# Windowed attention in halves of 64 queries, with the softmax denominators summed on TensorE

## The diff under test

Each tile's queries are scored in two halves of 64, each against its 128 keys, so that all weights of a tile are 8 blocks of 128 x 128 (instead of 128 x 192), and the scores fill two PSUM banks. The exponentials no longer accumulate sums. The weights are transposed unscaled, in two sets of four through one bank; a matmul with a matrix of ones sums them to the denominators, in the layout of the output; VectorE takes the reciprocal of the 128 x 512 denominators and multiplies the weighed values with it as they leave PSUM. `ra` gets two buffers; keys are rotated before queries; the copy of the transposed queries moves from VectorE to ScalarE, and that of the output from ScalarE to the multiplication on VectorE. GpSimd copies values into a second layout (`vw`, now 128 rows of all heads, in two copies). The start of the counters also moves from SyncE's to VectorE's program.

```diff
-KEYS = WIN + TILE
+KEYS = 2 * WIN
...
-        ra = carve(1 * NE, 2 * INNER)
+        ra = [carve(1 * NE, 2 * INNER), carve(4 * NE, 2 * INNER)]
...
-        vw = sb("vw", [WIN, 2, H // 2, DH])
+        vw = sb("vw", [P, 2, INNER])
...
-        pr = carve(6 * NE, H // 2, 2 * KEYS)
-        rsum = sb("rsum", [P, H])
-        rinv = sb("rinv", [P, H])
+        pr = carve(6 * NE, H, KEYS)
+        ones = sb("ones", [P, DH])
         pT = carve(3 * NE, H, TILE)
-        pTw = carve(4 * NE, H // 2, TILE)
         oT = carve(5 * NE + INNER, INNER // P, TILE)
...
-                    for h in range(j, H, 2):
-                        ins = A.activation(pr[:, h // 2, j * KEYS:(j + 1) * KEYS], scores_of(h), ACT.Exp,
-                                           bias=nmx[:, place(h):place(h) + 1], accum_out=rsum[:, place(h):place(h) + 1])
+                    act.wait_ge(pT_ps, 2 * t + (START + j - 1))
+                    for g in range(H // 2):
+                        o = 4 * j + g
+                        ins = A.activation(pr[:, o, :], scores_of(j)[:, g, :], ACT.Exp, bias=nmx[:, o:o + 1])
                     ins.then_inc(p_ready, 1)
...
-                    act.wait_ge(pT_ps, 3 * t + (START + 1))
-                    A.copy(pT[:, 0:H // 2, :], bank(0).rearrange("p (a b) -> p a b", b=TILE)).then_inc(pT_ready, 1)
-                    act.wait_ge(pT_ps, 3 * t + (START + 3))
-                    A.copy(pTw[:, :, :], bank(2).rearrange("p (a b) -> p a b", b=TILE)).then_inc(pTw_ready, 1)
-
-                def copy_oT(t):
-                    act.wait_ge(pv_ps, t + (START + 1))
-                    A.copy(oT[:, :, :], bank(6).rearrange("p (a b) -> p a b", a=INNER // P)).then_inc(oT_ready, 1)
+                    act.wait_ge(pT_ps, 2 * t + (START + 1))
+                    A.copy(pT[:, 0:H // 2, :], bank(2).rearrange("p (a b) -> p a b", b=TILE)).then_inc(pT_ready, 1)
+
+                def copy_qT(t):
+                    act.wait_ge(qT_ps, t + (START + 1))
+                    A.copy(qT[:, :, :], bank(3).rearrange("p (a b) -> p a b", a=H // 2)).then_inc(qT_ready, 1)
...
+                def turn_p(t, j):
+
+                    pe.wait_ge(p_ready, 2 * t + (START + j + 1))
+                    if j:
+                        pe.wait_ge(pT_ready, t + (START + 1))
+                    else:
+                        pe.wait_ge(den_ready, t + START)
+                    for g in range(H // 2):
+                        ins = nc.tensor.transpose(bank(2)[:, g * P:(g + 1) * P], pr[:, 4 * j + g, :], ident[:, :])
+                    ins.then_inc(pT_ps, 1)
 
                 def weigh_v(t, u):
 
                     pe.wait_ge(v2_ready, t + (START + 1))
-                    pe.wait_ge(vw_ready, t + START)
+                    pe.wait_ge(vw_ready, t + (START + 1))
+                    pe.wait_ge(vh_ready, t + START)
                     pe.wait_ge(zb_done, t + START)
                     pe.wait_ge(pT_ready, t + (START + 1))
                     pe.wait_ge(pTo_ready, t + (START + 1))
-                    for g in range(H // 2):
-                        for j in range(2):
-                            h = 2 * g + j
-                            add(bank(6)[DH * j:DH * j + DH, g * P:(g + 1) * P], v2[:, u, h * DH:(h + 1) * DH],
-                                pT[:, (H // 2) * j + g, :], start=(g == 0))
-                    pe.wait_ge(pTw_ready, t + (START + 1))
                     plain(pe)
                     for g in range(H // 2):
-                        for j in range(2):
-                            rows = slice(WIN * j, WIN * j + WIN)
-                            h = 2 * g + j
-                            before = v2[rows, 1 - u, h * DH:(h + 1) * DH] if j else vw[:, u, g, :]
-                            ins = add(bank(6)[DH * j:DH * j + DH, g * P:(g + 1) * P], before, pTw[rows, g, :])
-                    ins.then_inc(pv_ps, 1)
+                        for i, v in enumerate((vw, v2)):
+                            for j in range(2):
+                                h, o = 2 * g + j, g * P + WIN * i
+                                mm(bank(6)[DH * j:DH * j + DH, o:o + WIN], v[:, u, h * DH:(h + 1) * DH],
+                                   pT[:, 4 * j + g, WIN * i:WIN * i + WIN])
+
+                def denominators(t):
+
+                    for j in range(2):
+                        ins = mm(bank(2)[DH * j:DH * j + DH, :], ones[:, :], pT[:, 4 * j:4 * j + 4, :])
+                    ins.then_inc(den_ps, 1)
 
...
                 def attend(t, u, off, left):
+                    if left >= 2:
+                        squares_q(t + 2)
                     copy_pT(t)
                     if left == 0:
                         inv_stds((n5,))
                     if left >= 1:
                         copy_kT(t + 1, 1 - u)
+                        copy_qT(t + 1)
                     if left >= 2:
-                        squares(t + 2)
+                        squares_k(t + 2)
                     if left >= 1:
                         shifted_v(t + 1, off + TILE)
                         exps(t + 1, 0)
+                    if left >= 2:
+                        inv_norms(t + 2)
+                    if left >= 1:
                         exps(t + 1, 1)
-                    copy_oT(t)
                     if left >= 1:
                         copy_v(t + 1, 1 - u)
                     if left == 1:
                         squares_of((n5, n5 + 1))
-                    if left >= 2:
-                        inv_norms(t + 2)
                     if left >= 4:
                         shifted(t + 4, u, off + 4 * TILE)
...
                 def attend(t, u, off, left):
-                    turn_p(t)
+                    turn_p(t, 0)
+                    if left >= 1:
+                        turn_qk(t + 1, 1 - u)
+                    turn_p(t, 1)
                     if left == 0:
                         mean_squares(2 + l, range(0, 2))
                     if left >= 1:
-                        turn_qk(t + 1)
                         masks(t + 1, mask_bf)
                         scores(t + 1, 1 - u)
                     weigh_v(t, u)
+                    denominators(t)
                     if left >= 1:
                         project_v(t + 1, 1 - u)
...
-                    s = PS[:, 2 * j * CH:(2 * j + 2) * CH].rearrange("p (b c) -> p b c", c=CH)[:, :, 0:2 * KEYS]
-                    V.tensor_reduce(nmx[:, 4 * j:4 * j + 4].rearrange("p (b e) -> p b e", e=2),
-                                    s.rearrange("p b (e k) -> p b e k", k=KEYS), AX_X, ALU.max,
-                                    negate=True).then_inc(max_ready, 1)
+                    V.tensor_reduce(nmx[:, 4 * j:4 * j + 4], scores_of(j), AX_X, ALU.max, negate=True).then_inc(max_ready, 1)
 
                 def copy_pT(t):
 
-                    dve.wait_ge(pT_ps, 3 * t + (START + 2))
-                    V.tensor_copy(pT[:, H // 2:H, :], bank(1).rearrange("p (a b) -> p a b", b=TILE)).then_inc(pTo_ready, 1)
-
-                def inverses(t, j):
-                    dve.wait_ge(p_ready, 2 * t + (START + j + 1))
-                    V.reciprocal(rinv[:, 4 * j:4 * j + 4], rsum[:, 4 * j:4 * j + 4]).then_inc(rinv_ready, 1)
-
-                def normalise(t, j):
-                    dve.wait_ge(rinv_ready, 2 * t + (START + j + 1))
-                    for h in range(j, H, 2):
-                        p_h = pr[:, h // 2, j * KEYS:(j + 1) * KEYS]
-                        ins = V.tensor_scalar(p_h, p_h, rinv[:, place(h):place(h) + 1], None, ALU.mult)
-                    ins.then_inc(pn_ready, 1)
+                    dve.wait_ge(pT_ps, 2 * t + (START + 2))
+                    V.tensor_copy(pT[:, H // 2:H, :], bank(2).rearrange("p (a b) -> p a b", b=TILE)).then_inc(pTo_ready, 1)
+
+                def divide(t):
+                    dve.wait_ge(den_ps, t + (START + 1))
+                    V.reciprocal(oT[:, :, :], bank(2).rearrange("p (a b) -> p a b", a=INNER // P)).then_inc(den_ready, 1)
+                    dve.wait_ge(den_ready, t + (START + 1))
+                    V.tensor_tensor(oT[:, :, :], oT[:, :, :], bank(6).rearrange("p (a b) -> p a b", a=INNER // P),
+                                    ALU.mult).then_inc(oT_ready, 1)
...
                 def attend(t, u, off, left):
+                    if left >= 2:
+                        rotate_k(t + 2, u, t + (2 - base))
                     copy_pT(t)
                     if left == 0:
                         normed(2 + l, (0,))
                     if left >= 1:
-                        copy_qT(t + 1)
-                    if left >= 2:
-                        rotate(t + 2, t + (2 - base))
-                    if left >= 1:
                         maxima(t + 1, 0)
                         maxima(t + 1, 1)
                     if left >= 2:
-                        add_parts(t + 2)
                         sum_squares(t + 2)
-                    if left >= 1:
-                        inverses(t + 1, 0)
```

(123 more changed lines are left out.)

133 lines of the change are left out of this document (52 added, 81 removed).

## The program it belongs to

```python
q, k = l2norm(q) * qs, l2norm(k) * ksc
q, k = rotary_xpos(q, k)
# blocks of 64 queries; each sees its own block of 64 keys and the one before
bq = q.reshape(b, h, w, 64, d) * 8.0
bk, bv = look_around(bk), look_around(bv)          # 128 keys for 64 queries
sim = einsum('bhwid,bhwjd->bhwij', bq, bk)
mask = (i < j) | (i > j + 64) | (j == -1)
attn = softmax(where(mask, -big, sim))
out = einsum('bhwij,bhwjd->bhwid', attn, bv)
x = x + out @ wo
```

## Baseline

| | before |
|---|---|
| median of 3 runs | 952.29 us |
| profiled execution, its own time | 955.47 us |
| span in the profile | 953.7 us |
| busy PE / DVE / ACT / POOL | 805.8 / 757.2 / 574.5 / 487.5 us |
| share of the chain that ended last: PE / DVE / ACT / issue | 40% / 26% / 18% / 13% |
| mean granted clock of TensorE | 0.958 of full speed |

### Its profile

One profiled execution on the slowest core, in us unless ns is written; L12 is line 12 of the kernel. 1 busy time (PEld: TensorE's weight loads), 2 busy tenths in 40 slices (PEclk: granted clock), 3 DMA queues, 4 the chain that ended last, 5 costly groups with the idle time before them and its releaser, 6 DMA issues.

```text
span 953.7 us, 17250 instructions
## 1 busy us (share of the span) xinstructions
PE 805.8 (84%) x4950; PEld 518.9 (54%) x4950; DVE 757.2 (79%) x2827; ACT 574.5 (60%) x1440; POOL 487.5 (51%) x376
## 2 busy tenths in 40 slices
PE   4767877878778787779879999999898999999887
PEld 2523555545555555447547666666435667666633
DVE  0839899999999999954559999997247999999533
ACT  3665555545555555453567777876634887777642
POOL 4002577777777777777134555553324555555100
PEclk9677899999999999999989999999998999999999
DMA  6700000000000000000000000000000000000001
GB/s 186 230 4 0 1 2 1 0 0 0 0 0 0 0 0 0 1 1 1 1 0 2 0 0 0 0 0 2 0 1 2 1 0 0 0 0 1 1 1 44
DMA packets 17691, 11.56 MB, mean 12 GB/s; under 512 B 6082, under 2 KB 16748, under 8 KB 17516
## 3 DMA queue, kind: packets, MB, share of 16 engines
q1 hardware_dynamic: 15932, 11.02, 3.7%
q10 hardware_dynamic: 1712, 0.01, 0.1%
HBM read 9.98 MB, written 1.05 MB: 12 GB/s over the span
## 4 chain that ended last, share of the span: by engine, by line
PE 40%; DVE 26%; ACT 18%; issue 13%; DVEq 1%; DMA 1%; SPq 0%; POOL 0%; ACTq 0%
PE PS L975 29%; DVE arena L1658 13%; ACT arena L834 8%; PE PS L1305 5%; ACT arena L711 4%; PE PS L979 4%; DVE nmx L1812 3%; DVE arena L1780 2%; DVE cand L1640 2%; PE PS L1272 2%; ACT arena L847 1%; DVE PS L1644 1%; DVE arena L1782 1%; DVE arena L1829 1%; DVE arena L1779 1%
## 5 line engine op out<-in xcount | busy, mean ns | idle before, releaser
L711 ACT COPY arena<-PS 128x512 f32<-128x512 f32 x256 | 131.7, 599 | 134.8 <-PE PS L975 134.8
L453 POOL TENSOR_TENSOR arena<-arena 128x1024 f32<-128x1024 f32 x64 | 151.0, 2359 | 111.6 <-DVE arena L1658 111.6
L975 PE MATMUL PS<-ZA,ZB 64*128 64x512 f32 x512 | 131.1, 627 | 75.0 <-DVE arena L1658 54.6
L1658 DVE SCALAR_TENSOR_TENSOR arena<-PS,thr,arena 128x1024 f32<-128x1024 f32 x128 | 158.5, 1279 | 22.1 <-ACT arena L711 19.4
L834 ACT ACTIVATE arena<-PS,nmx 128x192 f32<-128x192 f32 x256 | 103.7, 431 | 32.2 <-DVE nmx L1812 32.1
L975 PEld LDWEIGHTS PS<-ZA,ZB 64*128 64x128 f32 x512 | 50.4, 189 | 116.1 <-issue 116.1
L528 POOL TENSOR_TENSOR arena<-arena,rr 128x512 f32<-128x512 f32 x32 | 52.5, 1639 | 92.5 <-ACT rr L824 92.5
L522 POOL TENSOR_TENSOR arena<-arena 128x512 f32<-128x512 f32 x64 | 64.0, 1000 | 54.5 <-ACT arena L811 52.0
L453 POOL TENSOR_TENSOR rotL<-arena 128x1024 f32<-128x1024 f32 x32 | 75.5, 2360 | 2.8
L1829 DVE TENSOR_SCALAR arena<-arena,rinv 128x192 f32<-128x192 f32 x256 | 68.0, 329 | 1.1
L979 PE MATMUL PS<-arena 128*64 128x128 f32 (+1 forms) x768 | 67.7, 278 | 0.0
(11 more groups left out here) (224 smaller groups left out, 1862.9 us busy)
## 6 DMA issues: line engine op xcount, KB each, us to landing
rot_s<-in_rotary SPq DMA_DIRECT2D x1, 2048.0 KB
wqkv_s<-in_L_ffn_wqkv SPq DMA_DIRECT2D x1, 1536.0 KB
x_tok<-in_L_attn_x SPq DMA_DIRECT2D x4, 256.0 KB, 3.8
rotL<-in_L_ffn_wq SPq DMA_DIRECT2D x1, 1024.0 KB, 7.7
out<-x_tok SPq DMA_DIRECT2D x4, 256.0 KB, 2.3
wmod_s<-in_L_wmod SPq DMA_DIRECT2D x2, 384.0 KB, 5.5
w_s<-in_L_ffn_w SPq DMA_DIRECT2D x1, 682.0 KB
arena<-in_L_ffn_expert_down SPq DMA_DIRECT2D x1, 512.0 KB, 9.3
```

The lines of the kernel that those rows point to most:

```text
L453: nc.gpsimd.tensor_tensor(out, a, b, ALU.add).then_inc(added_ready, 1)
L711: A.copy(head_s[2 * p + j][:, n * CH:(n + 1) * CH], bank(2 * j + n)).then_inc(pair_ready, 1)
L975: return nc.tensor.matmul(o, w, m, start=start, stop=stop)
L1658: V.scalar_tensor_tensor(out=head_s[h], in0=PS[:, 2 * j * CH:2 * (j + 1) * CH], scalar=thr[:, u, h:h + 1], in1=head_s[h], op0=ALU.is_ge, o ...
```

## Timing with the edit

Run time went up by 7.5%.

The changed kernel takes 1023.98 us (median of 4 runs, 1021.46 to 1026.56) against 952.73 us before: a ratio of 1.0749, 95% interval 1.0711 to 1.0787, 71 us slower.

A forecast was written before the change was run, and what follows sets the result against it. The prediction took a ring over VectorE and TensorE to bound the attention loops: 12.2 us a passage against 10.8, times about 28, adds 39 us to 952, making 991; less slack, 984 us, range 930 to 1008.

The forecast's parts named there:

- The price of the reciprocal: VectorE's 128x512 reciprocal in the attention loops: about 3.1 us a passage, from 5 to 7 ns an element; called the uncertain term.
- VectorE's sum: Per attention passage VectorE loses 3.6 us and gains a 0.7 us multiplication out of PSUM and a reciprocal of about 3.1 us.
- TensorE's work: Per attention passage TensorE loses 0.5 us of transposes and 0.2 of masks, gains denominator matmuls, and stays near 10.3 us.
- the split weighing: On TensorE in each passage, weighing in twice as many matmuls of half the width costs nothing to 1 us.
- The two matmuls for the denominators: Two added 512-column TensorE matmuls on different halves of the columns: about 1.1 us together a passage if side by side.
- The ring: With a slow reciprocal, a chain over TensorE and VectorE, including scores, maxima, reciprocal and output projection, takes 12.2 us a passage.
- the step that failed: In the attention loops, 12.2 us a passage against 10.8, times about 28 full passages, adds 39 us.
- The 7 us taken off for the ends of the layers: Some slack where layers begin and end lowers the total from 991 to the forecast 984 us.
- The way to the other side: Reciprocal at one element a nanosecond; TensorE's 10.3 us sets the attention passage, total 938 us; faster by over 0.5%: 0.37.

## Review

### Why the forecast had the direction and missed the size

**The main cause.** The changed kernel is 71 us slower because one VectorE instruction, the reciprocal of 128x512 denominators, takes 3.35 us in every passage of the attention loops (the work of one tile), in a place where other engines wait for its end. With a copy of the same size (0.68 us) in its place the kernel takes 920.8 us and not 1024.0, 31 us less than before. With the inverse made on ScalarE as exp(-ln(x)), the same function, it takes 907.1 us, 44.5 us less than before. So the rest of the change, taken together, is a gain.

**The price of the reciprocal: near.** The prediction took 3.1 us for 512 columns from 21 ns over three or four elements; it measured 3.35 us. The Trainium skill (VectorE: DVE Perf Modes, First, the fixed hardware budget) says that the reciprocal is an iterated divide with a repeat count of 8. The runs agree in kind: 256 more columns add 1.60 us to a reciprocal (1748 to 3349 ns) and 0.32 us to a copy (360 to 681 ns), five times as much, though not eight times.

**VectorE's sum: near.** 3.6 us less and 3.8 us more were forecast; VectorE is busy 10.7 to 10.8 us a passage against 10.6 before.

**TensorE's work: too high, and summed wrongly.** The prediction said that it stays near 10.3 us a passage, but its own terms (0.7 us less, 1.1 us more, and nothing to 1 us for the split weighing) give 10.7 us or more. From one output projection to the next it was 10.5 us before and 9.4 us in the changed kernel (the first number behind the length of the stretch; first the kernel before, then the changed one):

```profile
609.84:620.75 10.91, 10.51 (x87) 7.37 (x87) 10.57 (x27) 8.62 (x30) 6.13 (x7) 1.00 0.00 0
530.28:542.79 12.51, 9.45 (x101) 5.80 (x101) 10.82 (x17) 6.86 (x20) 5.84 (x7) 0.98 0.00 0
```

The matmuls of the weights with the values, which were to cost up to 1 us more, went from 2.0 us to 1.0 us, and the scores, which the prediction left unchanged, from 1.5 to 1.0 us. The two matmuls for the denominators run side by side in 1.03 us, as forecast. The size of this term did not decide the outcome, because TensorE's work did not set the pace.

**The ring: nearly the right length, the wrong members.** A ring is a closed chain of work that each passage has to go round once. The prediction closed one of 12.2 us through scores, maxima and output projection on TensorE. At full clock the passage is 12.5 and 13.0 us in turns, about 12.7 on average, and what closes it is VectorE's fixed order with GpSimd: rotation of the keys, GpSimd's addition and two halvings of the squares, sum of squares, rotation of the queries, reciprocal, multiplication, addition, scaling. With TensorE held at full clock, taking 0.48 us from GpSimd's second halving took 0.5 us from each passage, and VectorE's wait for the scores did not grow. What TensorE's own ring would take at full clock was not measured by itself. The 0.5 us between 12.2 and 12.7, over 28 passages, is some 15 us of the miss.

**The clock: missing, and the step that failed.** The step was "12.2 us a passage against 10.8, times about 28 full passages: 39 us". It left TensorE idle for some 2 us a passage (12.2 less its 10.3 of work; it was 3 us, 12.5 less 9.4) and kept all its other work at the full-clock prices of the profile before. In the changed kernel TensorE waits 2.7 us a passage for the division, and its granted clock falls to half (1.2 of 2.4 GHz) for stretches all along both loops, 0.88 on average from 520 to 640 us where it was 1.00. Passages with half clock in them take 13.3 to 14.6 us, since the output projection and the transposes run slower, and these with the scores then carry the chain of waits. The chain of the changed kernel in one such passage (start us, us, what; L1820 is the reciprocal, L1822 the multiplication, L974 the output projection, L1301 and L1271 the transposes of the weights and of queries and keys, L978 masks and scores, L1811 the maxima):

```profile
635.01 3.27 DVE arena L1820
...
638.31 0.70 DVE arena L1822
...
639.05 2.07 PE PS L974 x8
641.12 0.85 PE PS L1301 x4
641.98 1.71 PE PS L1271 x8
643.68 0.85 PE PS L1301 x4
644.54 1.67 PE PS L978 x34
...
646.80 0.68 DVE nmx L1811
```

The output projection took 2.07 us there against 1.16 at full clock, and the eight transposes of queries and keys span 1.92 us there against 1.04 at full clock in the same kernel. With two useless matmuls (1.9 us) put into that wait and nothing else changed, the clock stayed full, every passage took the 12.5 or 13.0 us of a passage at full clock, and the kernel took 998.0 us instead of 1024.0: the clock costs 26 us. The Trainium skill (TensorE: Matmul & The Clock Gate, HAM oscillation — how this bites in real kernels) describes this oscillation in a kernel whose TensorE waits for DMA between bursts of matmuls. The runs show the same with a wait for VectorE: 2.7 us a passage for the division (granted clock 0.88 from 520 to 640 us), 1.5 us with half of the columns inverted (0.97) and 1.1 us with the useless matmuls (1.00).

**The sum.** Forecast 984 us, measured 1024 us. Of the 40 us missing, 26 are the clock and about 15 the longer ring. The 7 us taken off for the ends of the layers stand against 11 us by which the code outside the loops was shorter in the profile with the useless matmuls; what is left over, a few us, is no more than two executions of one kernel differ by. The range ended at 1008 us, and no term, rival or sign of being wrong in the prediction priced what a waiting TensorE does to its own speed.

**The way to the other side: right in kind, too small.** A fast reciprocal was to give 938 us; with a copy in its place it is 920.8 us, with passages of 9.9 and 10.3 us in turns, 10.1 on average. The forecast had put the passage at 10.3 us, all of it TensorE's work; TensorE is busy 9.4 us of it. Against before, the two loops are 21 us shorter in the profiles, where 14 us were forecast, and the forecast had nothing for the stretches ahead of and between the loops, which are 12 us shorter; what shortened them is open.

### What to carry to other kernels

Moving a division from a small tensor to a large one changes its price by more than the count of instructions: 8 reciprocal elements per row and tile became 512, and removing 2.3 us of normalising bought 3.35 us of reciprocal. Price a wide reciprocal of fp32 on VectorE at about 6.3 ns a column (1.60 us for 256), and where ScalarE has room and both functions are loaded, try exp(-ln(x)) there (1.2 us here). Where a change makes TensorE wait more than it did in every passage, add a term for its clock, and test it with useless matmuls in the wait.

### What the runs showed of the hardware

More work made the kernel faster: 1.9 us of useless matmuls in each passage took 26 us off the run, by keeping the granted clock at full speed. A RECIPROCAL of 128x512 fp32 took 3.35 us, one of 128x256 1.75 us and one of 128x4 0.17 us, so that the small one, the only one in the kernel before, shows almost nothing of the cost per column. Passages came in pairs of two lengths (12.5 and 13.0, 11.2 and 11.7, 9.9 and 10.3, 9.5 and 9.7 us) in every variant of the changed kernel at full clock, while the kernel before had 10.9 us throughout. The hardware loop holds two tiles, and the chain of the kernel with the useless matmuls has the loop's own end (L288) on VectorE in the longer passage of 12.96 us and not in the shorter one of 12.50:

```profile
593.76 0.06 DVEq L288
...
594.05 0.06 DVEq L288
```

From the residual addition's end to the next tile's first register operation VectorE lost 0.44 us there (593.73 to 594.17) and 0.05 us in the shorter passage (581.23 to 581.28), nearly all of the difference. That it is the same in the other variants is an inference.
